# A one-core Trainium2 kernel: the last wave of a test-time training pass reordered around the gradient of W1

## The chip, the core and the metric

The kernel runs as one launch on one core of a Trainium2 chip (the others are idle). The metric is the device time of that launch in microseconds; the figure is the median of three executions. One further execution was recorded by the hardware profiler, and every row below comes from it.

## What is computed

The input x has 8 x 256 tokens of 128 features: N = 2048 tokens, four blocks of 512. Two sublayers follow each other, each `x = x + layernorm(sublayer(layernorm(x)))`.

The first is a memory with test-time training. The reference, cut:

```python
keys, queries, values = x @ Wk + bk, x @ Wq + bq, x @ Wv + bv
alr = 0.1 * sigmoid(x @ Wlr + blr)
# _lmm(params, h): for W, b in params: h = h + silu(h @ W + b)
loss = sum(mean((_lmm(((W1, b1), (W2, b2)), keys) - values) ** 2, -1) * alr)
new  = p * (1 - LR * WD) - LR * g / (sqrt(g * g) + EPS)      # for W1, b1, W2, b2
out  = _lmm(new, queries)
```

So the gradients of W1 and W2 need all 2048 tokens before the first query can be answered: the gradients gw1 and gw2, then an Adam-like step, then the queries through the new weights.

The second sublayer is a mixture of 8 experts (128 to 256 to 128, exact gelu), the best 2 of 8 per token by a router, over all tokens:

```python
z = layernorm(x) * ln_g + ln_b
w = top-2 of softmax(z @ rW + rb), normalised
out = sum over experts e of w[e] * (gelu(z @ W1[e] + b1[e]) @ W2[e] + b2[e])
```

## The kernel before, in words

Each engine has its own program, and semaphores alone order them; the order within an engine is written out by hand. Activations of the first sublayer are kept feature-major (128 features in partitions, tokens along the row), a block of 512 tokens being one PSUM bank. 

*The waves.* `wave(w)` yields the steps of wave w as pairs (step, block), in one order for TensorE and ScalarE: `WAVE` is the order, `LAG` says which block each step works on (L205 to L221). TensorE runs the step that is named, ScalarE the copy or sigmoid that belongs to it. Steps: kp, v, q the products for keys, values, queries; z1, z2 the layers of the memory with sig1, sig2 and n1, n2 (1 - sigmoid) on ScalarE; alr the learning rate; dh1 the product with W2 transposed; k, h1, dz2, dz1 transpositions of a block to token-major form (four 128x128 transpositions by TensorE into bank 7, one copy out by ScalarE, `transposed`, L385 and L737); gw2 and gw1 the gradient products, four token tiles each accumulated in banks 0 and 4 over all blocks; x the transposition of the normalised input; fw the high part of a quarter of the experts' W1 (the experts' first product is made of three reduced-precision products of a high and a low part). All transpositions share bank 7, so each waits for the copy of the one before (`TURNS`, `turn`). Wave 4 (`w == NB`, L213) is the end: dh1, dz2, q0, gw2, dz1, q1, gw1, q2, q3. ScalarE loads the table of Silu, by a first use on one column, ahead of the copy of the last keys (L799).

*VectorE in a wave* (L1046 to L1059): `layer1(w)` (s1, h1), `layer1_back(w-1)` (dh1, dz1), `target(w)`, `layer1_slope(w)`, `fw1_low(w)` (the low part of a quarter of the experts' W1, not in the last wave), `layer2(w)` (s2, e, m2, dp, dz2). Then the last low part, the Adam of W2 and of the biases interleaved (`adam`, five dependent steps each), and the Adam of W1.

*Behind the new weights* (L598 to L615 on TensorE, L845 to L855 on ScalarE, L1262 to L1277 on VectorE) the queries go in five pieces: two halves of block 0 (pieces 0 and 1), then blocks 1 to 3 (pieces 2 to 4). A piece: product with the new W1 (`rz1_product`), silu (`silu1`), hidden sum (`hidden_sum`), product with the new W2 (`rz2_product`, or split in `rz2_query` on the query and `rz2_rest` on the silu), silu (`silu2`). Pieces 0 and 1 are then transposed, normalised, added to x (`norm_r`, `residual`), normalised again (`norm_z`), transposed (`z_transpose`) and split in high and low parts (`z_high`, `z_feature_major`, `z_low`), which the experts wait for. GpSimd makes each 1/sqrt(variance) by one power (L337).

*The experts* run in 32 slots, block by block and expert by expert: two hidden products of three passes each (`hidden(n)`, two slots ahead), gelu on ScalarE, 16 small output products (`output`), and on VectorE the weighted sum (`add_expert`). Work for the next block lies in fixed slots. The last four experts are taken half a block at a time (`output_pair`, `add_pair`), so that the first half can be normalised (`y_stats`, `y_centre`, `y_last`) and written out (part 3 of `PARTS`) while the other is still summed.

## Time and profile before

| | us |
|---|---|
| median of three runs | 182.47 (182.44 to 183.13) |
| the profiled execution, whole | 182.53 |
| its span, first to last instruction | 180.7 |
| TensorE busy (PE) | 169.3 (94%) |
| VectorE busy (DVE) | 139.2 (77%) |
| ScalarE busy (ACT) | 96.5 (53%) |
| GpSimd busy (POOL) | 26.3 (15%) |
| mean granted TensorE clock | 0.992 |

A row of the timeline has start, duration, engine, line of the kernel, operation, output and inputs, shape, count of merged instructions, and in brackets the idle time before it and what ended it. PE is TensorE's matmul (the ends of its instructions are modelled: the next one may start up to 0.16 us before), PEld its weight load, SPq the queue of the engine that issues transfers. Rows of the stretches have length, busy time and count for each engine, granted clock, DMA share and GB/s. Names are shortened by the profile: `fW_hi` is `fW1_hi`, `s` is s1 or s2 (or r_s1, r_s2), `sig` sig1 or sig2 or the tile that shares their place.

### The profile page before, as it was taken

What the parts mean: (1) busy time and instruction counts of PE and PEld (TensorE: products, weight loads), DVE (VectorE), ACT (ScalarE), POOL (GpSimd) and SP (SyncE); (2) the same over time, 40 slices, a digit from 0 to 9 for tenths busy, and PEclk for the clock granted to TensorE, in tenths of its full rate; (3) what the DMA queues carried; (4) which work ended last, traced back from release to release, by engine and by line L of the source; (5) the groups of instructions that cost most, each with busy time, mean ns of one, the idle gap of its engine ahead of it and who ended that gap; (6) DMA issues with size and microseconds to landing.
All of it is one profiled execution on the core that took longest, in us unless ns stands there. A gap on an engine that the chain in (4) does not pass through costs nothing.

```text
span 180.7 us, 3144 instructions
## 1 busy us (share of the span) xinstructions
PE 169.3 (94%) x1044; PEld 137.5 (76%) x1044; DVE 139.2 (77%) x544; ACT 96.5 (53%) x169; POOL 26.3 (15%) x37
## 2 busy tenths in 40 slices
PE   6888999998999999999999999999999999999960
PEld 6534466666557388889989999999999998999960
DVE  3899998998765889897485699676889775448692
ACT  3159776768554685447438336636336725436411
POOL 2460000000001444240000115000016000002011
PEclk9999999999999999999999999999999999999996
DMA  5992000000000000000000000100000100000100
GB/s 118 297 337 75 6 0 4 0 0 2 0 0 4 0 2 0 0 4 0 4 0 2 0 4 0 58 0 0 5 0 0 63 0 0 0 4 2 58 29 29
DMA packets 3567, 4.99 MB, mean 28 GB/s; under 512 B 352, under 2 KB 2016, under 8 KB 3552
## 3 DMA queue, kind: packets, MB, share of 16 engines
q1 hardware_dynamic: 3552, 4.81, 8.6%
q8 instruction: 8, 0.13, 0.3%
q14 instruction: 7, 0.06, 0.1%
HBM read 3.76 MB, written 1.05 MB: 27 GB/s over the span
## 4 chain that ended last, share of the span: by engine, by line
PE 77%; DVE 14%; issue 3%; ACT 1%; DMA 1%; POOL 1%; ACTq 0%; DVEq 0%; POOLq 0%
PE bank L383 72%; PE bank L391 4%; DVE stats L928 2%; DVE xn_tok L941 2%; DMA x_tok<-in_x_dram 1%; DVE mv L931 1%; POOL rstd L337 1%; PE bank L574 1%; DVE gate L1155 1%; DVE vpe L936 1%; DVE xnT L1074 1%; DVE alrT L1130 1%; PE bank L561 0%; DVE sig L1005 0%; DVE h1T L970 0%
## 5 line engine op out<-in xcount | busy, mean ns | idle before, releaser
L1208 DVE SCALAR_TENSOR_TENSOR xnT<-bank,w_tok,xnT 128x128 f32<-128x128 f32 x112 | 31.5, 345 | 21.5 <-PE bank L383 20.9
L337 POOL TENSOR_TENSOR rstd<-vpe,minus_half 128x4 f32<-128x4 f32 (+1 forms) x25 | 22.8, 919 | 150.6 <-DVE vpe L936 137.0
L383 PE MATMUL bank<-z_hi,fW_hi 128*128 128x512 f32 (+1 forms) x67 | 28.5, 428 | 0.2 <-ACT z_hi L723 0.2
L383 PE MATMUL bank<-z_hi,fW_lo 128*128 128x512 f32 (+1 forms) x67 | 25.3, 381 | 0.0
L383 PE MATMUL bank<-z_lo,fW_hi 128*128 128x512 f32 (+1 forms) x67 | 25.0, 385 | 0.0
L383 PEld LDWEIGHTS bank<-fW_sb,sig 128*128 128x128 f32 x192 | 23.1, 192 | 0.8
L383 PE MATMUL bank<-fW_sb,sig 128*128 128x128 f32 x192 | 23.4, 275 | 0.0
L862 ACT ACTIVATE sig<-bank,early_sb 128x512 f32<-128x512 f32 x24 | 15.9, 686 | 10.2 <-PE bank L383 10.2
L383 PEld LDWEIGHTS bank<-fW_sb,h1T 128*128 128x128 f32 x160 | 19.3, 192 | 1.1 <-issue 0.4
L383 PEld LDWEIGHTS bank<-fW_sb,k_tok 128*128 128x128 f32 x160 | 19.5, 191 | 0.8
L862 ACT ACTIVATE k_tok<-bank,early_sb 128x512 f32<-128x512 f32 x20 | 13.5, 687 | 11.6 <-PE bank L383 11.6
L383 PE MATMUL bank<-fW_sb,k_tok 128*128 128x128 f32 x160 | 19.6, 275 | 0.0
L383 PE MATMUL bank<-fW_sb,h1T 128*128 128x128 f32 x160 | 19.5, 275 | 0.0
L862 ACT ACTIVATE h1T<-bank,early_sb 128x512 f32<-128x512 f32 x20 | 13.4, 686 | 8.6 <-PE bank L383 8.6
L383 PEld LDWEIGHTS bank<-z_lo,fW_hi 128*128 128x128 f32 x67 | 12.3, 188 | 2.7
L383 PEld LDWEIGHTS bank<-z_hi,fW_hi 128*128 128x128 f32 x67 | 12.7, 190 | 2.0 <-issue 0.7
L383 PEld LDWEIGHTS bank<-z_hi,fW_lo 128*128 128x128 f32 x67 | 12.7, 190 | 1.6 <-issue 0.2
L383 PE MATMUL bank<-xnT,early_sb 128*128 128x512 f32 x24 | 12.1, 600 | 1.2 <-ACT xnT L740 0.8
L931 DVE BATCH_NORM_AGGREGATE mv<-stats 128x2 f32<-128x6 f32 x64 | 6.5, 160 | 0.7
L383 PEld LDWEIGHTS bank<-xnT,early_sb 128*128 128x128 f32 x24 | 4.0, 190 | 4.0 <-issue 2.9
L830 ACT ACTIVATE gate<-gate 128x32 f32<-128x32 f32 x4 | 0.9, 231 | 11.1 <-DVE gate L1155 11.1
L727 ACT ACTIVATE sig<-bank,early_sb 128x512 f32<-128x512 f32 x8 | 5.5, 688 | 2.4 <-PE bank L383 2.2
(143 smaller groups left out, 276.8 us busy)
## 6 DMA issues: line engine op xcount, KB each, us to landing
fW_raw<-in_fW_dram SPq DMA_DIRECT2D x1, 1024.0 KB, 9.4
x_tok<-in_x_dram SPq DMA_DIRECT2D x3, 256.0 KB, 4.6
out_dram<-xn_tok SPq DMA_DIRECT2D x3, 256.0 KB, 2.5
early_sb<-in_early_dram SPq DMA_DIRECT2D x1, 268.0 KB, 3.5
late_sb<-in_late_dram SPq DMA_DIRECT2D x1, 264.0 KB, 5.1
x_tok<-in_x_dram SPq DMA_DIRECT2D x2, 128.0 KB, 2.6
b_raw<-in_late_dram SPq DMA_DIRECT2D x16, 4.0 KB
out_dram<-xn_tok SPq DMA_DIRECT2D x2, 128.0 KB, 1.9
```

Of the source, the lines that this page charges most:

```text
L337: pool.tensor_tensor(rstd[:, ln, where], vpe[:, ln, where], minus_half[:, 0:where.stop - where.start], ALU.pow).then_inc(rstd_ready[ln], 1)
L383: return pe.matmul(out_, lhsT, rhs, start=start, stop=stop)
L391: last = pe.transpose(bank[7][:, i * P:(i + 1) * P], pieces(i), ident[:])
L574: last = pe.transpose(bank[Z_BANK[p]][:, i * P:(i + 1) * P], zt_tok[:, t, :], ident[:])
L727: act.activation(cut(into, b), source[:], ACT.Sigmoid, bias=bias).then_inc(s, 1)
L862: act.activation(g_buf[n % G_RING], bank[H_BANK[n % len(H_BANK)]][:], ACT.Gelu, bias=col(FB1 + n % UB)).then_inc(g_done, 1)
L928: last = dve.bn_stats(stats[:, t, :], source(i, t))
L931: last = dve.bn_aggr(mv[:, ln, t, :], stats[:, t, :])
L936: dve.tensor_scalar(vpe[:, ln, where], mv[:, ln, where, 1], LN_EPS, None, ALU.add).then_inc(vpe_ready[ln], 1)
L941: last = dve.tensor_scalar(into[:, t, :], source[:, t, :], mv[:, ln, t, 0:1], scale[:, t:t + 1], ALU.subtract, ALU.mult)
L1074: dve.tensor_tensor(piece(r_h1T, p), piece(r_s1, p), piece(qT, p), ALU.add).then_inc(rh1_done, 1)
L1208: last = dve.scalar_tensor_tensor(out=y_tok[:, t, :], in0=bank[Y_BANK[m % len(Y_BANK)]][:, i * P:(i + 1) * P], scalar=w_tok[:, t, e:e + 1] ...
```

## The change

Eight edits, all in order and place of existing work; nothing is computed otherwise.

1. The last full wave has its own order: after alr come the dz1 transposition of block 2, the keys of block 3 (`last_k`), gw2 and gw1. The keys of block 3 are transposed into bank 3, which the first layer's product has left, and so take no turn in bank 7; ScalarE copies them with `last_keys_out`.
2. Wave 4 has dz1 ahead of gw2, gw1 next, and q1, q2, q3 behind it. ScalarE copies q3 only after the first two silus. The Silu table is loaded ahead of the copy of dz2 in wave 4.
3. VectorE: the slope of layer 1 of the last block comes after `layer2`.
4. VectorE: no low part in the waves. Quarter 0 stands ahead of the wait for gw2, quarters 1 and 2 behind the first two hidden sums, quarter 3 in slot 2 of the experts; TensorE waits for three of them at the experts' start and for the fourth at hidden product 12.
5. VectorE: the biases' Adam alone, then two steps of W2's, then W1's whole, then the rest of W2's. The first product with W2 waits for it.
6. The query product of piece 2 (`rz2_query(2)`) moves on TensorE from ahead of the products with W1 to behind the transpositions of pieces 0 and 1.
7. The transposition of the first z half and `z_high(0)` go ahead of piece 3's last product and its silu.
8. At the end `y_last` of the last but one part comes after the sums and statistics of the last part.

```diff
@@ -193,6 +193,7 @@
             "shift_ready", "centred", "lg_read", "dp_done"))
+        last_k_tr, last_k_out = sem("last_k_tr"), sem("last_k_out")
         half_bias, halved, tanh_ready, last_s2_done = (sem(n) for n in (
@@ -210,10 +211,15 @@
         def wave(w):
+            last = NB - 1
+            if w == last:
+                yield from (("dh1", last - 1), ("dz2", last - 1), ("z2", last), ("h1", last), ("n2", last),
+                            ("alr", last), ("dz1", last - 1), ("last_k", last), ("gw2", last - 1),
+                            ("gw1", last - 1))
+                return
             if w == NB:
-                last = NB - 1
-                yield from (("dh1", last), ("dz2", last), ("q", 0), ("gw2", last), ("dz1", last), ("q", 1),
-                            ("gw1", last), ("q", 2), ("q", 3))
+                yield from (("dh1", last), ("dz2", last), ("q", 0), ("dz1", last), ("gw2", last),
+                            ("gw1", last), ("q", 1), ("q", 2), ("q", 3))
                 return
@@ -461,8 +467,18 @@
                 mm(bank[6][:], w2T_sb, cut(dz2T, b)).then_inc(dh1_mm, 1)
+            def last_keys(b):
+                pe.wait_ge(sig1_ready, NB)
+                pe.wait_ge(s1_done, NB)
+                for i in range(TB):
+                    last = pe.transpose(bank[3][:, i * P:(i + 1) * P],
+                                        kT[:, b * BLOCK + i * P:b * BLOCK + (i + 1) * P], ident[:])
+                last.then_inc(last_k_tr, 1)
+
             def gradient(into, left, right, b, kind, done):
                 pe.wait_ge(tr_out, turn(kind, b) + 1)
+                if (kind, b) == ("dz1", NB - 1):
+                    pe.wait_ge(last_k_out, 1)
                 for t in tiles(b):
@@ -493,6 +509,7 @@
                 "dz1": lambda b: token_major("dz1", dz1T, b, dz1_done),
+                "last_k": last_keys,
                 "gw2": lambda b: gradient(bank[0][:, 0:P], h1_tok, dz2_tok, b, "dz2", gw2_mm),
@@ -519,6 +536,7 @@
                 if p == 0:
+                    pe.wait_ge(w2n_ready, 1)
                     pe.wait_ge(dh1_done, NB)
@@ -528,9 +546,6 @@
             def rz2_query(p):
-                if p == 2:
-                    pe.wait_ge(w2n_ready, 1)
-                    pe.wait_ge(qT_ready, 2)
                 if p == 3:
@@ -595,7 +610,6 @@
                 mm(bank[B2_BANK][:], wT[:, b * P:(b + 1) * P], b2_diag[:]).then_inc(b2_mm, 1)
-            rz2_query(2)
             rz1_product(0)
@@ -605,13 +619,14 @@
             token_major_rest(1)
+            rz2_query(2)
             rz1_part(2, slice(HALF * P, BLOCK), True)
...
             rz2_query(3)
+            z_transpose(0)
             rz2_rest(3)
-            z_transpose(0)
             z_transpose(1)
@@ -624,6 +639,8 @@
                 s = slice(i * P, (i + 1) * P)
+                if n == UB // PIECES * (PIECES - 1):
+                    pe.wait_ge(fw_lo_done, PIECES)
                 if i == 0:
@@ -677,7 +694,7 @@
                 token_tiles(m, bank[LAST_BANK[k % len(LAST_BANK)]], range(half * HALF, half * HALF + HALF))
-            pe.wait_ge(fw_lo_done, PIECES)
+            pe.wait_ge(fw_lo_done, PIECES - 1)
             for slot in range(-AHEAD, STEPS):
@@ -758,6 +775,10 @@
                 one_less(b, sig2, nsig2, sig2_ready, dz2_done, nsig2_ready)
+            def last_keys_out(b):
+                act.wait_ge(last_k_tr, 1)
+                act.activation(tok(k_tok, b), bank3(3), ACT.Identity).then_inc(last_k_out, 1)
+
             def fw1_high(piece):
@@ -789,6 +810,7 @@
                 "n1": nsig1_out, "n2": nsig2_out, "fw": fw1_high,
+                "last_k": last_keys_out,
                 "k": lambda b: transposed("k", b, tok(k_tok, b)),
@@ -796,9 +818,9 @@
                 for what, b in wave(w):
-                    if (what, b) == ("k", NB - 1):
+                    if (what, b) == ("dz2", NB - 1):
                         act.activation(warm[:], minus_half[:, 0:1], ACT.Silu).then_inc(table_ready, 1)
-                    if what in steps:
+                    if what in steps and (what, b) != ("q", NB - 1):
                         steps[what](b)
@@ -844,14 +866,15 @@
             silu1(1)
+            qT_out(NB - 1)
             silu2(0)
...
             silu1(4)
+            z_high(0)
             silu2(3)
-            z_high(0)
             z_high(1)
@@ -1052,25 +1075,29 @@
                     target(w)
+                if w < NB - 1:
                     layer1_slope(w)
-                if w < NB - 1:
-                    fw1_low(w)
                 if w < NB:
                     layer2(w)
-            fw1_low(NB - 1)
-            dve.wait_ge(late_in, 16)
-            dve.wait_ge(gw2_mm, 1)
+                if w == NB - 1:
+                    layer1_slope(w)
             dve.wait_ge(dz1_done, NB)
...
             biases = adam(bn[:], cols[:, B1:B1 + 2], gbs[:], gb_tmp[:], gb[:, 0, 0:2], bn_ready)
-            run(second, biases)
+            run(biases)
+            fw1_low(0)
+            dve.wait_ge(late_in, 16)
+            dve.wait_ge(gw2_mm, 1)
+            next(second)
+            next(second)
             dve.wait_ge(gw1_mm, 1)
             run(adam(w1n[:], w1_sb, bank[4][:, 0:P], adam_tmp[:, 2, :], adam_tmp[:, 3, :], w1n_ready))
+            run(second)
             def hidden_sum(p):
                 dve.wait_ge(rs1_ready, p + 1)
-                dve.wait_ge(qT_ready, NB)
+                dve.wait_ge(qT_ready, max(p, 1))
                 dve.tensor_tensor(piece(r_h1T, p), piece(r_s1, p), piece(qT, p), ALU.add).then_inc(rh1_done, 1)
@@ -1261,6 +1288,8 @@
             hidden_sum(1)
+            fw1_low(1)
+            fw1_low(2)
             run(norm_r(0))
@@ -1290,6 +1319,8 @@
                     norm_z(2)
+                if slot == 2:
+                    fw1_low(3)
                 if slot == HIDDEN_SUM:
@@ -1320,13 +1351,11 @@
             y_centre(NB - 1)
-            add_pair(LAST)
-            add_pair(LAST + 1)
-            y_last(NB - 1)
-            for k in range(LAST + 2, 2 * LAST):
+            for k in range(LAST, 2 * LAST):
                 add_pair(k)
...
             y_centre(NB)
+            y_last(NB - 1)
             y_last(NB)
```

## Rows read from the trace of the kernel before

**Rows 1.** The page's chain that ended last, shares of the span by engine.

```profile
PE 77%; DVE 14%; issue 3%; ACT 1%; DMA 1%; POOL 1%; ACTq 0%; DVEq 0%; POOLq 0%
```

**Rows 2.** Busy time of each engine in three stretches (columns: PE, PEld, DVE, ACT, POOL, clock, DMA).

```profile
20.36:29.36 9.00, 9.00 (x45) 5.69 (x45) 8.83 (x16) 5.82 (x12) 0.00 (x0) 1.00 0.01 2
37.39:44.79 7.40, 6.68 (x40) 4.45 (x39) 6.91 (x13) 6.53 (x11) 0.00 (x0) 1.00 0.00 1
72.16:174.82 102.66, 102.66 (x723) 94.13 (x722) 76.29 (x346) 50.96 (x91) 12.70 (x13) 1.00 0.03 9
```

**Rows 3.** Low parts by groups (count, busy, mean ns); wave 0's end in the timeline.

```profile
L1012 DVE TENSOR_TENSOR fW_lo<-fW_raw,fW_hi 128x512 fp32r<-128x512 f32 x4 | 2.7, 687 | 0.0
...
20.36 1.13 PE L383 MATMUL bank<-sig,late_sb 128*128 128x512 f32 x2 [0.23 <-DVE sig L1005]
```

**Rows 4.** Timeline, last full wave: sig2, s2, gw1, dz2, dh1 on TensorE and VectorE.

```profile
39.86 0.69 ACT L727 ACTIVATE sig<-bank,early_sb 128x512 f32<-128x512 f32 x1
...
41.05 0.75 DVE L991 SCALAR_TENSOR_TENSOR s<-bank,early_sb,sig 128x512 f32<-128x512 f32 x1
...
43.36 1.16 PE L383 MATMUL bank<-h1T,k_tok 128*128 128x128 f32 x8 [0.69 <-ACT h1T L740]
43.76 0.69 DVE L1005 SCALAR_TENSOR_TENSOR sig<-nsig,alrT 128x512 f32<-128x512 f32 x1
...
44.79 1.02 PE L383 MATMUL bank<-sig,late_sb 128*128 128x512 f32 x2
...
45.85 0.69 DVE L1018 TENSOR_TENSOR vT<-bank,alrT 128x512 f32<-128x512 f32 x1 [1.39 <-PE bank L383]
```

**Rows 5.** Timeline: gw2 and dz1, table, gw1, q2 and q3, W1's Adam, product with W1.

```profile
41.18 1.05 PE L383 MATMUL bank<-kT,h_tok 128*128 128x128 f32 x8
...
42.07 0.60 PE L391 MATMUL bank<-ident,sig 128*128 128x128 f32 x4
...
43.32 1.28 ACT L800 ACT_TABLE_LOAD   x1
...
49.34 1.15 PE L383 MATMUL bank<-h1T,k_tok 128*128 128x128 f32 x8
...
50.33 1.88 PE L383 MATMUL bank<-xnT,late_sb 128*128 128x512 f32 x4
...
50.74 0.28 DVE L1027 TENSOR_SCALAR adam_tmp<-bank 128x128 f32<-128x128 f32 x1
...
53.04 1.56 PE L383 MATMUL bank<-qT,w1n 128*128 128x256 f32 x6
```

**Rows 6.** Timeline: hidden sums, product with W2, statistics, last silu, z_low; fifth expert's sum.

```profile
54.29 0.85 DVE L1074 TENSOR_TENSOR xnT<-s,qT 128x256 f32<-128x256 f32 x2 [1.30 <-ACT s L809]
...
54.86 0.67 PE L383 MATMUL bank<-xnT,w2n 128*128 128x256 f32 x2 [0.25 <-DVE xnT L1074]
...
56.89 0.50 DVE L928 BATCH_NORM_STATS2 stats<-bank 128x6 f32<-128x128 f32 x2 [1.75 <-PE bank L383]
...
62.70 0.69 ACT L814 ACTIVATE s<-bank,bn 128x512 f32<-128x512 f32 x1 [1.03 <-PE bank L383]
...
65.36 0.43 DVE L1135 TENSOR_TENSOR z_lo<-alrT,z_hi 128x256 fp32r<-128x256 f32 x1
...
85.76 1.13 DVE L1208 SCALAR_TENSOR_TENSOR xnT<-bank,w_tok,xnT 128x128 f32<-128x128 f32 x4 [1.22 <-PE bank L383]
```

**Rows 7.** Timeline: GpSimd's power beside VectorE at 65.95; the tail.

```profile
65.95 1.28 POOL L337 TENSOR_TENSOR rstd<-vpe,minus_half 128x2 f32<-128x2 f32 x1 [3.33 <-DVE vpe L936]
...
174.63 1.31 DVE L1220 SCALAR_TENSOR_TENSOR xnT<-bank,w_tok,xnT 128x128 f32<-128x128 f32 x4
...
177.03 0.70 POOL L337 TENSOR_TENSOR rstd<-vpe,minus_half 128x2 f32<-128x2 f32 x1 [3.36 <-DVE vpe L936]
...
177.82 0.61 DVE L1245 SCALAR_TENSOR_TENSOR xn_tok<-xnT,rstd,xn_tok 128x128 f32<-128x128 f32 x2 [0.80 <-ACT xnT L894]
...
178.46 0.33 SPq L320 DMA_DIRECT2D out_dram<-xn_tok  x1
```

## The prediction

> **What bounds the kernel now.** I read four views, in this order. The chain that ended last [rows 1] gives TensorE 77% and VectorE 14% of the span, so the reader should look for stretches in which TensorE's stream is whole and for those in which something feeds it. The stretches [rows 2] show both: from 72.16 to 174.82 us TensorE is busy 102.66 of 102.66, so whatever brings the start of this stretch forward brings its end forward by as much, and nothing inside it can. In the waves it is busy 9.00 of 9.00 too (20.36 to 29.36), but in the last full one only 6.68 of 7.40. Then the timeline, instruction by instruction, of the last waves and of what stands between them and the experts [rows 4 to 6], because there TensorE, ScalarE and VectorE hand each other one result at a time. Last the tail behind 174.82 [rows 7]: 5.9 us without TensorE. The granted clock was 1.00 in each of these stretches [rows 2], the upper of its two levels (2.4 GHz); I count no clock change.
>
> The sum is made against the profiled execution: 182.53 us, of which 180.7 are span and 1.8 lie around it. The median of the three runs is 182.47, 0.06 less. All times below are those of the old trace; "would be" times are in the same frame, before the shift of the first step is taken off.
>
> **The change, part by part.**
>
> *Low parts out of the waves.* Three subtractions of 0.69 us each [rows 3] leave VectorE's waves 0 to 2. In wave 0 TensorE idled 0.23 us for VectorE's dz2 [rows 3]; that goes. What is late next is TensorE itself: in wave 1 it has no gap [rows 2], so the other 0.46 us of this part and the two later ones buy nothing. Bounds 0 and 0.4 (its next transposition waits for a ScalarE copy anyway); I take **0.25**.
>
> *Last full wave.* In order the chain is sig2 on ScalarE, then five VectorE steps (s2, e, m2, dp, dz2), then TensorE's product for dh1. Today VectorE does the slope of layer 1 ahead of s2, so s2 starts at 41.05 although sig2 ended at 39.86 + 0.69 = 40.55 [rows 4]. With the slope behind, s2 starts at 40.59 (a hand-over costs 0.04, as from 45.81 to 45.85), 0.46 sooner; dz2 then ends at 43.76 + 0.69 - 0.46 = 43.99 and TensorE could start at 44.05. Is it free? Today it waits for the dz1 copy until 43.36, does gw1 and the keys' transposition, and starts dh1 at 44.79 [rows 4], 0.3 after dz2 was there. New order from 41.18: dz1 transposition 0.44, keys into bank 3 0.44, gw2 0.89 (41.18 to 42.07 for eight small products [rows 5]), gw1 0.89: free at 43.84. The dz1 copy is queued on ScalarE behind three operations (h1 copy, nsig2, alr) that follow sig2's end at 40.55 by about 1.65 together, and so ends near 42.75, before gw1 needs it at 42.95. So dh1 starts at 44.05, **0.74** sooner; the slope (0.68) lies in VectorE's wait for dh1, which is 1.39 us today [rows 4]. The added wait of the keys is on sig1 and s1 of this block, which both engines did before s2; queued behind it are gw2 and gw1, which are not late. The keys' copy moves from 44.99 to about 42.7. The table load for Silu, 1.28 us and a first use of 0.2 [rows 5], now runs 43.3 to 44.8, and dz2's copy isn't wanted before 45.5. If that cover went, only dz2's copy would slip, by at most the 1.5; gw2 needs it at 47.0, so up to 0.9 is still free.
>
> *To the new W1.* dh1 on TensorE 44.05 to 45.07, then VectorE's dh1 from 45.11 and dz1 from 45.84 (0.69 each and the hand-over [rows 4]), so that dz1's transposition starts at 46.60. Ahead of gw1 now lies gw2 instead of q1: transposition 0.44, gw2 0.89, so gw1 at 47.93 (its copy, ended 47.84, is just ahead of it), its last product ends 1.05 later, at 48.98. VectorE meanwhile does the bias steps, the low part of quarter 0 (0.69) and two steps of W2's Adam, free at about 48.9. W1's Adam takes 53.04 - 50.74 = 2.30 us up to TensorE's start [rows 5], so W1 is usable at 51.32. Today gw1 starts at 49.34 and W1's Adam, waiting for both gw1 and the W2 steps ahead of it, at 50.74. TensorE has to put q1, q2, q3 behind gw1: 48.82, 49.68, and q3 at 50.62, since it takes bank 2 back from q1's copy (as long as the 0.69 of a sigmoid, from 49.88); it ends 51.48. So the first product with W1 starts at 51.5, not 53.04: **1.54** in all, the 0.74 among them.
>
> *Behind the new W1.* W2's last three Adam steps (2.30 less the two first, 0.32 each, and the hand-over: 1.6 [rows 5]) now stand ahead of VectorE's hidden sum. They end about 52.8; the sum's own input, the silu of the first product, is there at 52.75. VectorE idled 1.30 us at this place [rows 6], which is the cover, gone to the last tenth. The low parts of quarters 1 and 2 (1.3) fall into the next idle time, 1.75 us [rows 6]. So the 1.54 survives to the product with W2 (today 54.86, 0.57 behind the hidden sum's start [rows 6]). The query product of piece 2, 0.86 us, used to lie in TensorE's wait for W1 and now stands ahead of the rest of the stream; the transposition of the first z half moves ahead of piece 3's last product, which pays for it. What is left, counted from the product with W2: piece 3's product ends at 8.88 and not at 7.80 (62.66 less 54.86, its silu following at 62.70 [rows 6]), being behind one more product of 0.86 and the first transposition of 0.22; its silu, ahead of the second z_high on ScalarE, delays that one by 0.55; VectorE's first z passes cover 0.38 of it, so the second z_low, today at 65.36 [rows 6], slips by 0.17 and the first experts' products by 0.22. I take **-0.2**, bounds 0 and -0.86 (all of the moved product on the path).
>
> *Quarter 3.* Its low part lies in slot 2; the wait for it moves to the thirteenth hidden product, in slot 4. VectorE idled 1.22 us ahead of the fifth expert's sum [rows 6], more than the 0.69: nothing.
>
> *The tail.* Without y_last(3) (0.6) ahead of the last two sums, the last of them needn't start later than TensorE's end at 174.82 plus 0.04. It ends at 175.47 and not 175.94 [rows 7]: 0.47. y_last(3) then lies in VectorE's wait for ScalarE and GpSimd, 0.80 long [rows 7]. Its output transfer is issued (0.33 us on the SP queue [rows 7]) about 0.9 ahead of the last one, so that queue is free. But GpSimd's power for the last rstd then runs beside it. The trace shows what this costs: that same operation took 0.70 alone and 1.28 at 65.95, where VectorE ran a 128x512 addition of two SBUF tensors beside it [rows 7]; it ended 0.55 after that addition. y_last(3) reads two SBUF tensors as well and would end at 177.08, so rstd ends at 177.63 and the final step starts at 177.67, not 177.82: **0.15** of the 0.47 is left. Bounds 0 and 0.47.
>
> The Trainium skill, GPSIMD Engine Reference, section 8 (Key points), says that GpSimd shares its SBUF interfaces with VectorE, with contention at VectorE instructions in a two-port mode or with two SBUF inputs. It speaks against this part of the change, and the 1.28 agrees with it; by a reading of the trace that leaves this one row aside as chance the tail would keep 0.47, and the time would be 0.3 lower.
>
> **Sum:** 0.25 + 1.54 - 0.2 + 0.15 = 1.74. 182.53 - 1.74 = 180.79 on the profiled execution, 180.7 for the median.
>
> **The rivals.**
>
> *More stays on the path behind W1.* The moved query product counts whole, 0.86 and not 0.2, since ScalarE takes piece 3's silu ahead of the second z_high. For it: every engine has only tenths of slack there. Against: the first z half, on which most depends, overtakes. 182.53 - 0.25 - 1.54 + 0.86 - 0.15 = 181.45, so 181.4. Chance 0.14.
>
> *The last full wave isn't freed.* VectorE's five steps still end where they do, because ScalarE (sig2, nsig2, alr in a row) is the feeder, or TensorE meets a late copy. Then 0.74 falls away: 181.5. For it: ScalarE is busy 6.53 of 7.40 [rows 2]. Against: sig2 was ready 0.5 ahead of s2. Chance 0.08.
>
> *No contention in the tail, and wave 0 gives its 0.4.* 182.53 - 0.4 - 1.54 + 0.1 - 0.47, so 180.2. Chance 0.11.
>
> *VectorE becomes the bound behind W1: slower.* Between W1's Adam and the first statistics VectorE gets W2's three steps and two low parts, 1.6 + 1.3 = 2.9 us. If its idle time there weren't usable, all of it would come behind W1 and the gain of 1.94 would be turned into 182.53 - 1.94 + 2.9 + 0.2, 183.6. It decides as soon as less than 1.0 of the 2.9 is covered. For it: the 1.30 is used up to the last tenth. Against: 1.30 and 1.75 [rows 6] are 3.05 together. Chance 0.05.
>
> **How the numbers follow.** The forecast has 0.62, the rivals 0.14, 0.08, 0.11 and 0.05. The range, 179.9 to 181.6, takes in the first three rivals with the bounds of the unknown terms (0.1 for hand-overs at the low end) and leaves out the slow one and the worst joint cases. About 0.5% (0.9 us, 181.55) is what a measurement here can tell from no change. The forecast and the third rival are faster by more; the first two stand at that border, and I count somewhat over half of their 0.22 as faster: 0.85. Within 0.5%: 0.10. Slower: 0.05.
>
> **What would show it.** Taking wave 0's shift off: dh1 of the last block starts near 43.8 and behind gw1; the first product with W1 near 51.25 directly behind q3; the hidden sum directly behind W2's last step; the product with W2 near 53.1; TensorE's whole stretch starting near 70.6 and ending near 173.2; GpSimd's last rstd well over 0.70. Wrong would be: a wait of TensorE for W1 or W2 of more than 0.3, VectorE without idle time ahead of the first statistics, a gap at the thirteenth hidden product, or a second z_high more than 0.6 late against the first.

## The result, and the profile after

| | before | after | predicted |
|---|---|---|---|
| median of six runs each, us | 182.57 | 181.95 (181.8 to 181.98) | 180.7 (179.9 to 181.6) |
| ratio, with its 95% interval | | 0.9956 [0.9942, 0.9969] | |
| the profiled execution, us | 182.53 | 181.80 | 180.79 |
| its span, us | 180.7 | 180.0 | |
| TensorE, VectorE busy, us | 169.3, 139.2 | 169.6, 139.9 | |

The kernel became faster, by 0.44%, and the time lies above the range. In the profiled executions the gain is 0.73 us where the sum said 1.74. The question is where the other 1.01 us went. Whatever the edit, executions differ by up to 1.5 us in what lies ahead of the first dh1 (20.03 in the changed kernel's trace, 20.05 to 21.57 in those of the experiments), so what an edit did is read between marks of one trace that lie behind that point.

The page's chain that ended last, of the changed kernel, shares of the span by engine; it answers to [rows 1]:

```profile
PE 76%; DVE 17%; issue 2%; DMA 1%; ACT 1%; POOL 0%; DVEq 0%; ACTq 0%
```

TensorE 76 and VectorE 17, from 77 and 14: the end still hangs on TensorE's stream, but a little more of it on what VectorE feeds.

Busy time in the stretches of the changed kernel that answer to the second and the third of [rows 2] (columns as there):

```profile
37.24:43.90 6.66, 6.62 (x40) 4.26 (x39) 5.89 (x12) 6.29 (x11) 0.00 (x0) 1.00 0.00 1
71.24:174.32 103.08, 102.93 (x724) 94.20 (x722) 76.67 (x346) 50.90 (x91) 12.69 (x13) 1.00 0.03 9
```

The last full wave is 6.66 us long and not 7.40, and TensorE is busy in all but 0.04 of it. But the long stretch of the experts, whole before, now lasts 103.08 for 102.93 busy, and it ends only 0.50 sooner than the old one. The granted clock is 1.00 in both, the level of 2.4 GHz.

The timeline of the changed kernel at the marks which the prediction set. Lines are those of the changed kernel: L389 is its L383 of before, L1041 its L1018, L1101 its L1074:

```profile
20.03 1.02 PE L389 MATMUL bank<-sig,late_sb 128*128 128x512 f32 x2
...
42.91 1.06 PE L389 MATMUL bank<-h1T,k_tok 128*128 128x128 f32 x8
...
43.90 1.12 PE L389 MATMUL bank<-sig,late_sb 128*128 128x512 f32 x2
45.06 0.69 DVE L1041 TENSOR_TENSOR vT<-bank,alrT 128x512 f32<-128x512 f32 x1 [0.61 <-PE bank L389]
...
47.93 1.11 PE L389 MATMUL bank<-h1T,k_tok 128*128 128x128 f32 x8
...
49.08 0.29 DVE L1050 TENSOR_SCALAR adam_tmp<-bank 128x128 f32<-128x128 f32 x1 [0.26 <-PE bank L389]
...
51.71 1.46 PE L389 MATMUL bank<-qT,w1n 128*128 128x256 f32 x6
52.56 0.29 DVE L1055 SCALAR_TENSOR_TENSOR w2n<-late_sb,adam_tmp 128x128 f32<-128x128 f32 x1
52.85 0.86 DVE L1101 TENSOR_TENSOR xnT<-s,qT 128x256 f32<-128x256 f32 x2
53.42 0.67 PE L389 MATMUL bank<-xnT,w2n 128*128 128x256 f32 x2 [0.25 <-DVE xnT L1101]
...
55.45 0.50 DVE L951 BATCH_NORM_STATS2 stats<-bank 128x6 f32<-128x128 f32 x2 [0.54 <-PE bank L389]
...
64.09 0.42 DVE L1162 TENSOR_TENSOR z_lo<-alrT,z_hi 128x256 fp32r<-128x256 f32 x1
```

The wait for dz2 in wave 0 is gone, dh1 of the last block (43.90) starts behind gw1 (42.91), W1's Adam starts 1.66 sooner (49.08 for 50.74), and the hidden sum (52.85) follows W2's last step directly. VectorE's idle time ahead of the first statistics fell from 1.75 to 0.54, as the two low parts took it.

A lead is the start in the old trace less the start in the new one. The table reads the same marks in both; the last column is the lead which the prediction's terms add up to at that mark.

| mark | before | after | lead | predicted |
|---|---|---|---|---|
| dh1, first block | 20.36 | 20.03 | 0.33 | 0.25 |
| dh1, third block | 37.39 | 37.24 | 0.15 | 0.25 |
| dh1, last block | 44.79 | 43.90 | 0.89 | 0.99 |
| first product with W1 | 53.04 | 51.71 | 1.33 | 1.79 |
| first product with W2 | 54.86 | 53.42 | 1.44 | 1.79 |
| transposition of the router's weights | 71.83 | 70.91 | 0.92 | 1.59 |
| TensorE's end | 174.82 | 174.32 | 0.50 | 1.59 |
| last step of VectorE | 177.82 | 177.09 | 0.73 | 1.74 |

Of the 0.33 at the first dh1 only 0.15 is left at the third. The last full wave then brings its 0.74. So the new lead was there in large part at the product with W2 (1.44), and two places gave some of it back: 0.52 on the way to the router's weights, of which the prediction had 0.2, and 0.42 in the experts, of which it had nothing. The first place, in the timeline of the changed kernel:

```profile
64.67 2.45 POOL L343 TENSOR_TENSOR rstd<-vpe,minus_half 128x2 f32<-128x2 f32 x2 [3.50 <-DVE vpe L959]
64.71 0.68 DVE L1101 TENSOR_TENSOR xnT<-s,qT 128x512 f32<-128x512 f32 x1
65.87 0.69 DVE L1109 TENSOR_TENSOR vT<-s,xnT 128x512 f32<-128x512 f32 x1 [0.48 <-DVE xnT L1101]
...
67.10 0.61 POOL L365 TENSOR_SCALAR b_diag<-b_raw 128x512 fp32r<-128x512 f32 x1
67.11 0.64 DVE L1178 TENSOR_SCALAR chosen<-ranked 128x8 f32<-128x8 f32 x1
67.80 1.28 POOL L367 TENSOR_TENSOR b_diag<-b_raw,b_diag 64x512 fp32r<-64x512 f32 x1
67.83 1.30 DVE L1182 SCALAR_TENSOR_TENSOR gate<-pair_sum,lg 128x32 f32<-128x32 f32 x1
...
70.91 0.33 PE L602 MATMUL bank<-ident,w_parts 128*128 128x128 f32 x1 [0.30 <-DVE w_parts L1207]
```

L1109 is `retrieved_sum(2)`; its input is VectorE's own, ready at 65.39, and it starts at 65.87. What runs beside it are GpSimd's two powers: the first takes 1.28 (64.67 to 65.95), and the retrieved sum starts only as it ends; the second takes 1.19. In the trace of the kernel before the same two sums stand 0.10 apart, beside the first power of 1.28 at 65.95 [rows 7]:

```profile
65.99 0.69 DVE L1074 TENSOR_TENSOR xnT<-s,qT 128x512 f32<-128x512 f32 x1
66.78 0.69 DVE L1082 TENSOR_TENSOR vT<-s,xnT 128x512 f32<-128x512 f32 x1
```

Then a scaling of 128x8 elements takes 0.64 and a step of 128x32 takes 1.30, each beside a step of GpSimd on the biases of the experts (the old trace has 0.64 and 1.30 there too). At the end of this chain TensorE waits 0.30 for the router's weights. In the old trace they were ready at 71.78 and TensorE took them at 71.83 without a wait, so there was hardly any slack for the sum's delay. The second place:

```profile
81.03 0.68 DVE L1035 TENSOR_TENSOR fW_lo<-fW_raw,fW_hi 128x512 fp32r<-128x512 f32 x1
...
81.77 0.19 PEld L389 LDWEIGHTS bank<-z_hi,fW_hi 128*128 128x128 f32 x1 [0.39 <-DVE fW_lo L1035]
81.77 0.50 PE L389 MATMUL bank<-z_hi,fW_hi 128*128 128x512 f32 x1 [0.15 <-DVE fW_lo L1035]
```

The thirteenth hidden product, in slot 4 of TensorE, waits for the low part of quarter 3, which VectorE does in its slot 2. The tail, last:

```profile
172.38 2.75 DVE L1247 SCALAR_TENSOR_TENSOR xnT<-bank,w_tok,xnT 128x128 f32<-128x128 f32 x8
...
176.21 0.80 POOL L343 TENSOR_TENSOR rstd<-vpe,minus_half 128x2 f32<-128x2 f32 x1 [3.03 <-DVE vpe L959]
...
177.09 0.61 DVE L1272 SCALAR_TENSOR_TENSOR xn_tok<-xnT,rstd,xn_tok 128x128 f32<-128x128 f32 x2 [0.38 <-ACT xnT L917]
```

The eight last sums run back to back and end at 175.13, 0.81 behind TensorE; from TensorE's end to the last step it is 2.77 us, where it was 3.00.

### The profile page after: what moved, and what is told of

It is laid out like the page before. It is cut to its first block, busy times and chain, and to the rows that moved or that the text cites. A ratio compares the mean times of both kernels' runs of the same rounds, so it can differ in the third digit from the quotient of the medians.

```text
span 180.0 us, 3145 instructions
## 1 busy us (share of the span) xinstructions
PE 169.6 (94%) x1044; PEld 137.5 (76%) x1044; DVE 139.9 (78%) x544; ACT 96.2 (53%) x169; POOL 26.8 (15%) x37
## 3 DMA queue, kind: packets, MB, share of 16 engines
HBM read 3.76 MB, written 1.05 MB: 27 GB/s over the span
## 4 chain that ended last, share of the span: by engine, by line
PE 76%; DVE 17%; issue 2%; DMA 1%; ACT 1%; POOL 0%; DVEq 0%; ACTq 0%
PE bank L389 70%; PE bank L397 4%; DVE stats L951 3%; DVE xnT L1235 2%; DVE xnT L1247 2%; DVE mv L954 1%; DVE xn_tok L964 1%; DMA x_tok<-in_x_dram 1%; DVE vpe L959 1%; DVE gate L1182 1%; DVE xnT L1218 1%; PE bank L589 1%; DVE xnT L1101 1%; DVE xn_tok L1132 1%; DVE h_tok L964 1%
## 5 line engine op out<-in xcount | busy, mean ns | idle before, releaser
L343 POOL TENSOR_TENSOR rstd<-vpe,minus_half 128x4 f32<-128x4 f32 (+1 forms) x25 | 23.3, 938 | 149.4 <-DVE vpe L959 135.7
L389 PE MATMUL bank<-z_hi,fW_hi 128*128 128x512 f32 (+1 forms) x67 | 28.7, 430 | 0.5 <-ACT z_hi L740 0.3
L389 PE MATMUL bank<-z_hi,fW_lo 128*128 128x512 f32 (+1 forms) x67 | 25.4, 381 | 0.0
L389 PE MATMUL bank<-z_lo,fW_hi 128*128 128x512 f32 (+1 forms) x67 | 24.9, 384 | 0.0
L389 PEld LDWEIGHTS bank<-fW_sb,sig 128*128 128x128 f32 x192 | 23.1, 192 | 0.8
L389 PE MATMUL bank<-fW_sb,sig 128*128 128x128 f32 x192 | 23.4, 275 | 0.0
L885 ACT ACTIVATE sig<-bank,early_sb 128x512 f32<-128x512 f32 x24 | 15.9, 685 | 10.3 <-PE bank L389 10.3
L389 PEld LDWEIGHTS bank<-fW_sb,h1T 128*128 128x128 f32 x160 | 19.3, 192 | 1.1 <-issue 0.4
L389 PEld LDWEIGHTS bank<-fW_sb,k_tok 128*128 128x128 f32 x160 | 19.5, 192 | 0.8
L389 PE MATMUL bank<-fW_sb,k_tok 128*128 128x128 f32 x160 | 19.6, 275 | 0.0
L389 PE MATMUL bank<-fW_sb,h1T 128*128 128x128 f32 x160 | 19.5, 276 | 0.0
L389 PEld LDWEIGHTS bank<-z_hi,fW_hi 128*128 128x128 f32 x67 | 12.8, 191 | 2.4 <-ACT z_hi L740 0.5
L389 PEld LDWEIGHTS bank<-z_lo,fW_hi 128*128 128x128 f32 x67 | 12.2, 188 | 2.6
L389 PEld LDWEIGHTS bank<-z_hi,fW_lo 128*128 128x128 f32 x67 | 12.7, 190 | 1.6 <-issue 0.2
L389 PE MATMUL bank<-xnT,early_sb 128*128 128x512 f32 x24 | 12.1, 601 | 1.1 <-ACT xnT L757 0.8
L389 PEld LDWEIGHTS bank<-xnT,early_sb 128*128 128x128 f32 x24 | 4.0, 191 | 4.0 <-issue 2.9
L397 PEld LDWEIGHTS bank<-ident,sig 128*128 128x128 f32 x32 | 3.6, 141 | 4.4 <-issue 3.4
```

The lines of the kernel that those rows point to most:

```text
L343: pool.tensor_tensor(rstd[:, ln, where], vpe[:, ln, where], minus_half[:, 0:where.stop - where.start], ALU.pow).then_inc(rstd_ready[ln], 1)
L389: return pe.matmul(out_, lhsT, rhs, start=start, stop=stop)
L397: last = pe.transpose(bank[7][:, i * P:(i + 1) * P], pieces(i), ident[:])
L885: act.activation(g_buf[n % G_RING], bank[H_BANK[n % len(H_BANK)]][:], ACT.Gelu, bias=col(FB1 + n % UB)).then_inc(g_done, 1)
```

## The experiments

Every kernel below is the changed one with the edit that is shown; only the last but one has three, and the last none. Ratios are to the kernel before on the same chip (medians there 182.82 for the first four, 182.80 for the next four, 182.97 for the last four). Beside some medians the lowest time is given too.

**1. Quarter 3's low part two slots sooner.**

```diff
                 if slot == 0:
                     run(norm_r(2))
+                    fw1_low(3)
...
-                if slot == 2:
-                    fw1_low(3)
```

> The changed kernel with one step moved: VectorE makes the low part of quarter 3 in slot 0, directly behind the statistics of piece 2 (where it then idles 0.62 us ahead of the first sum of a block), not in slot 2. Theory: the 0.42 us by which the changed kernel's lead shrinks between 70.9 and 102.7 us is TensorE's wait of 0.4 us at hidden product 12 for that low part, and nothing else; it goes, the stretch from the first w transposition to TensorE's last product gets 0.4 shorter and the time falls from 181.95 to about 181.55. Rival: VectorE simply has 0.7 us more to do in block 0 and TensorE waits for it at another place (an output product that waits for a sum): then the wait at hidden product 12 goes but the stretch is as long as before, 181.9.

Median 181.49, ratio 0.9928 [0.9911, 0.9945]. The product with W2 (53.43) and the transposition of the router's weights (70.95) are where they were, and the thirteenth hidden product has no wait:

```profile
72.22 0.68 DVE L1035 TENSOR_TENSOR fW_lo<-fW_raw,fW_hi 128x512 fp32r<-128x512 f32 x1
...
77.60 0.48 PE L389 MATMUL bank<-z_hi,fW_hi 128*128 128x512 f32 x1
...
81.41 0.47 PE L389 MATMUL bank<-z_hi,fW_hi 128*128 128x512 f32 x1
```

From the hidden product at 77.60 to this one 3.81, in the changed kernel 4.21 (77.56 to 81.77). TensorE's last end is 173.92, 0.40 sooner. So that wait cost 0.40: the largest single loss, and shown by this edit.

**2. The tail in the old order.**

```diff
-            for k in range(LAST, 2 * LAST):
-                add_pair(k)
+            add_pair(LAST)
+            add_pair(LAST + 1)
+            y_last(NB - 1)
+            for k in range(LAST + 2, 2 * LAST):
+                add_pair(k)
             run(y_stats(NB))
             y_centre(NB)
-            y_last(NB - 1)
             y_last(NB)
```

> The changed kernel with the old order of the tail: y_last of the last but one part stands again ahead of the last two sums. Theory: the new tail is worth 0.23 us (the last step starts 2.77 behind TensorE's end in the changed kernel and 3.00 in the one before), so 182.2; GpSimd's last power takes 0.70 again and not 0.80. Rivals: the contention of GpSimd and VectorE costs all that the new order gains, 181.95; or the whole 0.47 of the sums counts, 182.4.

Median 182.54 (lowest 182.03), ratio 0.9987 [0.9968, 1.0005]. TensorE's last end is 175.74, the last step starts 3.00 behind it, not 2.77:

```profile
177.95 0.70 POOL L343 TENSOR_TENSOR rstd<-vpe,minus_half 128x2 f32<-128x2 f32 x1 [3.36 <-DVE vpe L959]
```

GpSimd's last power, 0.80 in the changed kernel, takes 0.70 here, with no VectorE step beside it. So the edit of the tail is worth 0.23.

**3. The low parts back in the waves.**

```diff
                 if w < NB - 1:
                     layer1_slope(w)
+                    fw1_low(w)
...
             run(biases)
-            fw1_low(0)
+            fw1_low(3)
...
-            fw1_low(1)
-            fw1_low(2)
...
-                if slot == 2:
-                    fw1_low(3)
```

> The changed kernel with the low parts of quarters 0 to 2 back in the waves and that of quarter 3 behind the biases' Adam, all ahead of the new W1 as before; all else as changed. Theory: in the waves the low parts cost only TensorE's 0.33 us in wave 0, since waves 1 and 2 are bound by TensorE, and the wait of 0.4 at hidden product 12 goes: about 0.1 less than the changed kernel in sum, 181.85. Rival: the order of the last wave needs VectorE free in waves 1 to 3 (its 1.7 us of new idle time there), and without that dh1 of the last block comes 0.7 or more later: 182.4 and up.

Median 181.39, ratio 0.9928 [0.9905, 0.9951], about 0.5 below what was expected. The wave's wait is back, and the leads up to the product with W2 are smaller by it (dh1 of the last block 44.17, that product 53.69, 0.27 later each, of which this trace has 0.06 ahead of wave 0's low part). But behind them nothing is given back:

```profile
20.49 1.12 PE L389 MATMUL bank<-sig,late_sb 128*128 128x512 f32 x2 [0.23 <-DVE sig L1028]
...
64.95 2.08 POOL L343 TENSOR_TENSOR rstd<-vpe,minus_half 128x2 f32<-128x2 f32 x2 [3.49 <-DVE vpe L959]
64.98 0.69 DVE L1102 TENSOR_TENSOR xnT<-s,qT 128x512 f32<-128x512 f32 x1
65.78 0.69 DVE L1110 TENSOR_TENSOR vT<-s,xnT 128x512 f32<-128x512 f32 x1
...
70.83 0.33 PE L602 MATMUL bank<-ident,w_parts 128*128 128x128 f32 x1
```

The retrieved sum follows 0.11 behind the hidden sum, as in the old trace, GpSimd's pair of powers takes 2.08 as there, and TensorE's last end is 173.82, 0.50 sooner than in the changed kernel. 0.40 of it is the missing wait of the thirteenth hidden product (experiment 1); on the router's chain, from the product with W2 to the weights' transposition, it is 17.14 for 17.49. Around the powers the order on both engines is the same in this kernel and the changed one. Taking the low parts out of the waves, as the changed kernel does it, was a net loss of about 0.5. 0.40 of the loss belongs to the place of quarter 3; why the retrieved sum's wait comes and goes with this edit isn't shown.

**4. GpSimd's steps on the experts' biases in the waves.** In the changed kernel they stand behind the powers of the router chain; here they come ahead of GpSimd's first power there.

```diff
+            pool.wait_ge(b2_in, 16 * P // E)
+            pool.tensor_scalar(b2_diag[:], b2_raw[:], 1.0, 0.0, ALU.mult, ALU.add).then_inc(b2_high, 1)
+            pool.wait_ge(b2_high, 1)
+            pool.tensor_tensor(b2_diag[2 * TE:, :], b2_raw[2 * TE:, :], b2_diag[2 * TE:, :].bitcast(F32),
+                               ALU.subtract).then_inc(b2_ready, 1)
+            pool.wait_ge(b2_ready, 1)
             piece_rsqrt(LR_, 0)
```

> The changed kernel with GpSimd's two steps on the experts' bias (0.61 and 1.28 us) moved ahead of its first power behind the waves, so that they run in the waves as soon as the bias has landed, and not beside the router's first choice. Theory: VectorE's copy of the chosen (0.64) and its gate step (1.30) are long only because GpSimd holds the SBUF interface that both use, and fall to the 0.17 and 0.19 of the later blocks; the router's chain gets 1.5 shorter and TensorE's wait of 0.30 for it goes: 181.65. The waves don't get longer, since VectorE has idle time in them now. Rivals: the two steps are long for a reason of their own (the first of their kind), 181.95; or VectorE's steps in the waves are stretched by up to 1.9 us on the path, 182.3 to 183.

Median 181.43, ratio 0.9938 [0.9916, 0.996]. The two steps run at 21.18 and 21.89. VectorE's chain on the router, timeline:

```profile
66.94 0.69 DVE L1109 TENSOR_TENSOR vT<-s,xnT 128x512 f32<-128x512 f32 x1 [0.46 <-DVE xnT L1101]
...
68.18 0.17 DVE L1178 TENSOR_SCALAR chosen<-ranked 128x8 f32<-128x8 f32 x1
...
68.45 0.19 DVE L1182 SCALAR_TENSOR_TENSOR gate<-pair_sum,lg 128x32 f32<-128x32 f32 x1
...
71.51 0.27 PE L602 MATMUL bank<-ident,w_parts 128*128 128x128 f32 x1
```

0.17 and 0.19 in place of 0.64 and 1.30; the weights' transposition has no wait and comes 17.02 behind the product with W2 (54.49), not 17.49. The 0.46 ahead of the retrieved sum stays, so it isn't the biases that cause it. The price shows where they went: one VectorE step of wave 1 (22.98) takes 1.05 in place of 0.69; the second dh1 isn't later for it (9.17 behind the first, 9.18 in the changed kernel).

**5. The two powers behind the sums.** VectorE asks for them only after its hidden and retrieved sums of piece 2.

```diff
-            residual_rest(0)
-            residual_rest(1)
             hidden_sum(2)
             retrieved_sum(2)
+            residual_rest(0)
+            residual_rest(1)
```

> The changed kernel with VectorE's residual_rest of pieces 0 and 1 (which starts GpSimd's two powers of L1) moved behind the hidden and the retrieved sum of piece 2. Theory: VectorE's 0.48 us of idle time between those two sums (0.10 in the kernel before) is GpSimd holding the SBUF interface for its power; without a power beside them the retrieved sum follows at once, and GpSimd's two powers take 1.5 together and not 2.45. The router's chain starts 0.35 earlier; what the powers and the bias steps behind them then do to the choice that follows is open, so 181.6 to 182.0. Rival: the gap is the hand-over of the first sum to the second, and stays: 181.95.

Median 181.3, below the 181.6 to 182.0 that was expected, ratio 0.991 [0.9876, 0.9944]. Timeline of GpSimd and VectorE:

```profile
65.31 0.69 DVE L1101 TENSOR_TENSOR xnT<-s,qT 128x512 f32<-128x512 f32 x1
66.10 0.69 DVE L1109 TENSOR_TENSOR vT<-s,xnT 128x512 f32<-128x512 f32 x1
...
66.95 1.36 POOL L343 TENSOR_TENSOR rstd<-vpe,minus_half 128x2 f32<-128x2 f32 x2 [4.89 <-DVE vpe L959]
...
69.00 1.31 POOL L367 TENSOR_TENSOR b_diag<-b_raw,b_diag 64x512 fp32r<-64x512 f32 x1
69.20 1.15 DVE L1198 SCALAR_TENSOR_TENSOR w_tok<-gate,picked 128x32 f32<-128x32 f32 x1
```

The 0.48 is gone, the pair of powers takes 1.36 and not 2.45, and the transposition (71.15) comes 16.85 behind the product with W2, without a wait. The biases' long step has slid to another victim (1.15 for what is 0.19 in experiment 4), which TensorE's slack now covers. So the 0.48 ahead of the retrieved sum is shown to come from a power being under way beside the sums. The rest of the 0.64 isn't the powers' alone: the choice and the gate step took 0.18 and 0.19 here too, since the biases' steps came later.

**6. One input less for the step beside the last power.** The step `y_last` of the last but one part reads one SBUF tensor instead of two; this kernel leaves out the addition of x1 for 256 tokens.

```diff
-            y_last(NB - 1)
+            dve.wait_ge(y_centred, 1)
+            dve.wait_ge(rstd_ready[LY], NB)
+            dve.wait_ge(centred, NB)
+            for t in range(part_tiles(NB - 1).start, part_tiles(NB - 1).stop):
+                last = dve.tensor_scalar(x1_tok[:, t, :], y_tok[:, t, :], rstd[:, LY, t:t + 1], 1.0, ALU.mult, ALU.mult)
+            last.then_inc(yn_done, 1)
             y_last(NB)
```

> The changed kernel with the last step of the last but one part made by a scaling with one SBUF input, not by a multiply-add with two; it leaves out the addition of x1 for 256 tokens. One look: theory (contention at two SBUF inputs): GpSimd's last power takes 0.70 and not 0.80, and the final step starts about 0.1 sooner behind TensorE's end than the 2.77 of the changed kernel. Rival (any VectorE work beside it, or chance): 0.80 again.

One execution, 182.96. VectorE and GpSimd in its timeline:

```profile
177.32 0.47 DVE L1362 TENSOR_SCALAR xn_tok<-xnT,rstd 128x128 f32<-128x128 f32 x2
177.42 0.73 POOL L343 TENSOR_TENSOR rstd<-vpe,minus_half 128x2 f32<-128x2 f32 x1 [3.03 <-DVE vpe L959]
```

0.73, between the 0.80 beside two inputs and the 0.70 alone, and so neither the 0.70 nor the 0.80 that were expected; from TensorE's end to the last step 2.71 for 2.77. The two steps beside it are also shorter (0.47 for 0.61), and one execution can't tell whether the second input or the length counts. That the power takes 0.80 in the new order of the tail and 0.70 in the old one (experiment 2) is shown; it is worth about 0.1.

**7. W2's Adam ahead of W1's.**

```diff
-            next(second)
-            next(second)
+            run(second)
             dve.wait_ge(gw1_mm, 1)
             run(adam(w1n[:], w1_sb, bank[4][:, 0:P], adam_tmp[:, 2, :], adam_tmp[:, 3, :], w1n_ready))
-            run(second)
```

> The changed kernel with W2's Adam whole ahead of W1's, as before; all else as changed. Theory: W1 is usable 1.3 us later (W1's Adam starts at 50.4 and not 49.1), W2's rest no longer stands ahead of the first hidden sum, and that sum is then bound by W1, silu and TensorE alone; the product with W2 starts about 1.1 later and the time is 183.0. Rival: W2's rest, 1.6 us, stands on the same path either way, so the order of the two is worth under 0.3: 182.2.

Median 183.55 (lowest 182.94), ratio 1.0033 [1.001, 1.0056]. TensorE waits for W1:

```profile
44.55 1.12 PE L389 MATMUL bank<-sig,late_sb 128*128 128x512 f32 x2
...
53.32 1.56 PE L389 MATMUL bank<-qT,w1n 128*128 128x256 f32 x6 [0.81 <-DVE w1n L1055]
...
55.14 0.67 PE L389 MATMUL bank<-xnT,w2n 128*128 128x256 f32 x2 [0.25 <-DVE xnT L1099]
```

From the last dh1 to the product with W2 it is 10.59, in the changed kernel 9.52 (43.90 to 53.42). The order of the two Adams is worth 1.07, more than the whole change brought.

**8. The last block's slope ahead of layer 2.**

```diff
-                if w < NB - 1:
+                if w < NB:
                     layer1_slope(w)
...
-                if w == NB - 1:
-                    layer1_slope(w)
```

> The changed kernel with the slope of layer 1 of the last block ahead of layer2 again. Theory: VectorE's five steps from s2 to dz2 set the start of dh1 of the last block; they all start 0.60 later, and so do dh1 and everything up to the experts: 182.5. Rival: TensorE, which is free at 43.8 in the changed kernel, or ScalarE is what sets it, so less than 0.3 of it arrives: under 182.2.

Median 182.82 (lowest 182.29), ratio 1.0001 [0.9974, 1.0028]. TensorE waits for VectorE's dz2 ahead of the last dh1:

```profile
44.39 1.12 PE L389 MATMUL bank<-sig,late_sb 128*128 128x512 f32 x2 [0.41 <-DVE sig L1028]
```

0.49 later than in the changed kernel, and TensorE's last end (174.82) is 0.50 later. A shift ahead of W1 arrives at the end whole. With the slope in front VectorE is the bound of that wave, with the slope behind TensorE is.

**9. q3 between the second and the third product with W1.** This takes TensorE's wait for bank 2 off the way to W1, and puts q3 ahead of the product with W2.

```diff
                 yield from (("dh1", last), ("dz2", last), ("q", 0), ("dz1", last), ("gw2", last),
-                            ("gw1", last), ("q", 1), ("q", 2), ("q", 3))
+                            ("gw1", last), ("q", 1), ("q", 2))
...
             rz1_product(1)
+            q_product(NB - 1)
```

> The changed kernel with the last query product (q3, 0.86 us, which waits for a bank) moved on TensorE from ahead of the products with the new W1 to between the second and the third. Theory: TensorE takes up W1 as soon as it is there, 0.3 us sooner, but VectorE's first hidden sum starts only when W2's Adam is done, so the product with W2 starts where it did and the time stays at 181.95, within 0.15. Rival: W1 to hidden sum is the bound and W2's rest has slack: 181.65.

Median 182.44 (lowest 182.0), ratio 0.9959 [0.9941, 0.9976], no gain. The product with W1 now waits 0.63 for W1 itself and starts 7.49 behind the last dh1 (44.43 to 51.92) instead of 7.81. But W2's last Adam step on VectorE stands at 53.09, 8.66 behind dh1, and in the changed kernel at 52.56, 8.66 as well, and the first hidden sum follows directly behind it in both. The product with W2 starts at 54.18, 9.75 behind dh1 for 9.52, as q3 now lies ahead of it; from dh1 to the weights' transposition it is 27.18 for 27.01. TensorE's queries and VectorE's Adams end together there, and the hidden sum doesn't come sooner when q3 alone is taken away.

**10. The first z half behind piece 3's last product.** The order of before, on TensorE and ScalarE.

```diff
             rz2_query(3)
-            z_transpose(0)
             rz2_rest(3)
+            z_transpose(0)
             z_transpose(1)
...
             silu1(4)
-            z_high(0)
             silu2(3)
+            z_high(0)
             z_high(1)
```

> The changed kernel with the first z transposition and z_high(0) behind piece 3's last product and its silu, as before; the query product of piece 2 stays where the change put it. Theory: the moved query product then counts nearly whole: the first z_high starts 1.2 us later relative to the product with W2, the second z_low 0.5 to 0.7, and the time is 182.5. Rival: the second half alone sets the experts' start and the order of the two is worth under 0.2.

Median 182.88 (lowest 182.57), ratio 0.9998 [0.9979, 1.0017]. VectorE's second z_low stands 11.36 behind the product with W2 (54.96 to 66.32); in the changed kernel it is 10.67. The weights' transposition follows by 18.20, not 17.49. This edit is worth 0.7 where the query product of piece 2 lies behind W1.

**11. Three edits together:** those of experiments 1, 4 and 5.

> The changed kernel with three edits tried singly: the low part of quarter 3 in slot 0, GpSimd's bias steps in the waves, residual_rest of pieces 0 and 1 behind the sums of piece 2. Theory: the wait at hidden product 12 (0.4) and GpSimd's hold on the router's chain are independent, the first worth 0.4; with the bias steps gone too, the chain has some 1.5 us of slack and TensorE's stream sets the start of the long stretch, so that of the two GpSimd edits together 0.6 to 0.7 arrives, not their sum: 180.9 in all, 1.9 below the kernel before on the same chip. Rival: the two GpSimd edits and the third add up fully (0.65 + 0.5 + 0.4), 180.4; or something else of block 0 becomes late and it stays at 181.3.

Median 180.73 (180.56 to 181.71), ratio 0.9879 [0.9857, 0.9902], the fastest of all. Its timeline around the router:

```profile
65.33 0.69 DVE L1109 TENSOR_TENSOR vT<-s,xnT 128x512 f32<-128x512 f32 x1
...
66.18 1.36 POOL L343 TENSOR_TENSOR rstd<-vpe,minus_half 128x2 f32<-128x2 f32 x2 [4.83 <-DVE vpe L959]
...
66.88 0.19 DVE L1178 TENSOR_SCALAR chosen<-ranked 128x8 f32<-128x8 f32 x1
...
68.86 0.23 DVE L1207 TENSOR_TENSOR w_parts<-w_tok,w_parts 128x64 fp32r<-128x64 f32 x1
...
70.39 0.27 PE L602 MATMUL bank<-ident,w_parts 128*128 128x128 f32 x1
```

The router's weights are ready 1.3 us before TensorE wants them, and the product with W2 to their transposition takes 16.86: the two edits on the router don't add up (4 alone 17.02, 5 alone 16.85): with either, TensorE has no wait for the weights. TensorE's last end is 173.30, 1.02 sooner than in the changed kernel: 0.52 of it stands at the weights' transposition (70.91 to 70.39), 0.50 comes behind it, most of that the wait of the thirteenth hidden product. It beats the kernel before by 1.2%, where the changed kernel beats it by 0.6% on the same chip (experiment 12).

**12. The changed kernel once more.**

> The changed kernel itself once more, beside the others on one chip, as their reference. Every theory expects its trace to repeat: dh1 of block 0 to the product with W2 33.4 us, from there to the w transposition 17.5 with 0.48 us of idle time ahead of the retrieved sum, from there to TensorE's end 103.4, from there to the last step 2.77; 181.9 to 182.1.

Median 181.85, ratio 0.994 [0.9917, 0.9963], an interval that overlaps that of the result. The marks repeat: the retrieved sum idles 0.46, GpSimd's pair takes 2.43, the transposition of the weights comes 17.48 behind the product with W2 and waits 0.31, and from TensorE's end to the last step it is 2.77.

## Why the prediction was wrong

*Low parts out of the waves, 0.25: the mechanism right, 0.15 of it left, and wrong for what the edit costs elsewhere.* The wait of 0.23 is gone and the first dh1 starts 0.33 sooner, but at the third dh1 the lead is 0.15. Behind the first dh1 TensorE's next transposition starts at 21.15, for 21.32 before, just behind the ScalarE copy that the prediction had named as the lower bound (it ends at 21.00 and ended at 20.95). Put back, the low parts cost the wave no more than 0.27 and the kernel still gets faster (experiment 3).

*Last full wave, 0.74: right.* From the third dh1 to the last it is 6.66 for 7.40, the 0.74 of the forecast. The last dh1 starts at 43.90 behind gw1 where the forecast was 43.8; the 0.10 is what wave 0 lacks. The rival in which the wave isn't freed fell: with the slope in front (experiment 8) VectorE holds TensorE for 0.41, without it there is no wait.

*To the new W1, 1.54: the mechanism right, the size short.* 1.33 less the 0.15 of wave 0 is 1.18, and 1.29 up to W2. The step that missed is the sum of hand-overs: the term took 0.04 for each and the shortest form of each product. From the last dh1 to VectorE's first step on it is 1.16 and not 1.06, from dz1's transposition to gw2 0.49 and not 0.44, from gw1 to W1's Adam 1.15 and not 1.09. The marks slip one by one, measured against the forecast less its shift of 0.25: dh1 0.10 (wave 0's), gw1 0.25 (47.93 for 47.68), the product with W1 0.46. VectorE's steps slip as well, the end of W2's Adam by 0.30, and the product with W2 comes 0.35 late: 0.10 from wave 0 and 0.25 from here. That W1's Adam comes first was worth its 1.07 (experiment 7). q3, which I held for the last thing ahead of the product with W1, was one of two bounds: experiment 9 moves it away and gains nothing.

*Behind the new W1, -0.2: the part that was costed came out exact, a part was left out.* The second z_low was to slip by 0.17 against the product with W2; it stands 10.67 behind it and not 10.50. (The second z_high, at 62.92, came 0.88 behind the end of the first, more than the 0.6 that I had named as a sign of being wrong, and the chain paid no more for it than the 0.17.) But the chain goes on from z_low over two sums and the router to its weights, and here the prediction had nothing. It used the row of GpSimd's power at 65.95 [rows 7] as a price for the tail only; that same row lies on the router's chain, and its other side is that VectorE's sums have to share the interface with it. In the new timing the retrieved sum starts only as GpSimd's first power ends, 0.48 behind the hidden sum and not 0.10, and TensorE, which didn't wait there, waits 0.30 for the weights. That is 0.32 beyond the -0.2. Experiments 4 and 5 remove TensorE's wait in two ways; 5 also removes the gap between the sums.

*Quarter 3, "nothing": the step that failed most, 0.42.* The prediction set the 0.69 of the low part against the 1.22 that VectorE idles ahead of the fifth expert's sum [rows 6], and found it covered. It is: VectorE loses nothing. But the deadline isn't VectorE's next step; it is TensorE's thirteenth hidden product. VectorE came to it at 81.03, in its slot 2, and TensorE wanted the result at 81.37 (77.56 and the 3.81 of experiment 1), already in its slot 4: VectorE sums what TensorE made earlier, and its slots lie behind. The prediction named a gap there as a sign that it was wrong; the sign came, and experiment 1 takes the 0.40 back. The prediction had also said of this long stretch that nothing inside it can bring its end forward; it didn't ask whether a wait put inside it can push the end back.

*The tail, 0.15: came 0.23, by two errors that cancel in part.* Of the 0.47 only 0.31 was there, because the eight sums, back to back for 2.75 us, are bound by VectorE and end 0.81 behind TensorE and not 0.65. The price of the power beside `y_last(3)` is 0.1 and not 0.32: it was taken from a row beside a 128x512 addition, and the two steps here are of 128x128 each. The Trainium skill, GPSIMD Engine Reference, section 8 (Key points), names contention at VectorE instructions with two SBUF inputs; the trace agrees that there is a cost (0.80 beside two inputs, 0.70 alone); the 0.73 with one input is a single trace. The cost isn't a constant: 0.58 beside the addition of 0.69, 0.10 beside the two steps of 0.61 together.

The losses against the sum: 0.35 at the product with W2 (hand-overs 0.25, wave 0 0.10), 0.32 on the router's chain, 0.42 in the experts, less 0.08 in the tail, which is the 1.01. Of the rivals none was it. "More stays on the path behind W1" named the place of the second loss, but as a queued product; the slow one fell, VectorE still idles 0.54 ahead of the first statistics. The measured 0.44% (0.6% in experiment 12) lies just inside the 0.5% that I called no change, to which I had given 0.10. I gave it so little because I had no rival in which several small things go wrong at once.

## What to carry to other kernels

Work that is moved into an engine's idle time has to be checked twice: that the engine has the time, and that it ends before the reader of its result, in the reader's own order, wants it. Two engines of a pipeline count the same slots at different times. And where GpSimd and VectorE stand beside each other on a chain, look whether one holds the other, before and after any shift: changing what GpSimd does beside the chain brought nearly as much here as the reorder itself: experiment 4 shortens the way from W2 to the router's weights by 0.47, experiment 5 by 0.64, and the whole change brought 0.73.
